# Graph attention: units grouped by four heads, exponentials while PSUM is evacuated, and attention scaled after its matmuls

**Profiler page.** One profiled execution on the slowest core, in us unless ns is written; L12 is line 12 of the kernel. 1 busy time (PEld: TensorE's weight loads), 2 busy tenths in 40 slices (PEclk: granted clock), 3 DMA queues, 4 the chain that ended last, 5 costly groups with the idle time before them and its releaser, 6 DMA issues.

```text
span 1258.3 us, 38971 instructions
## 1 busy us (share of the span) xinstructions
PE 1194.8 (95%) x13696; PEld 621.8 (49%) x13696; DVE 1097.4 (87%) x2346; ACT 1005.1 (80%) x1793; POOL 713.6 (57%) x651
## 2 busy tenths in 40 slices
PE   6899999999899998999989999899998999999988
PEld 4445554555445554455444555445554455544544
DVE  5798899988799888998879988899897998999995
ACT  3788788888688887888868888788787878888895
POOL 3577455674457645576445764557545575454553
PEclk9899999999899999999989999999998999999999
DMA  7541224313143131432314323153221531324201
GB/s 219 159 118 35 68 69 110 94 36 87 52 110 94 36 92 46 115 89 53 85 36 122 83 59 78 38 135 83 53 73 43 134 86 43 78 60 102 69 2 51
DMA packets 70347, 100.48 MB, mean 80 GB/s; under 512 B 10497, under 2 KB 36353, under 8 KB 70145
## 3 DMA queue, kind: packets, MB, share of 16 engines
q1 hardware_dynamic: 70144, 97.82, 29.7%
HBM read 22.28 MB, written 8.39 MB: 24 GB/s over the span
## 4 chain that ended last, share of the span: by engine, by line
PE 75%; DVE 10%; issue 8%; POOL 5%; SPq 1%; DMA 1%; DVEq 0%; ACT 0%; POOLq 0%; ACTq 0%
PE block_t L400 21%; PE scores L388 16%; PE parts L416 14%; PE prep L338 9%; PE prep L362 5%; PE prep L345 4%; DVE ring L536 4%; POOL ring L692 3%; PE prep L351 2%; DVE split L503 2%; DVE probs_t L550 2%; PE prep L332 1%; SPq L235 1%; POOL xh L215 1%; POOL res L700 1%
## 5 line engine op out<-in xcount | busy, mean ns | idle before, releaser
L692 POOL TENSOR_SCALAR ring<-ring,rowinv 128x1024 f32<-128x1024 f32 x512 | 574.3, 1124 | 511.9 <-DVE rowinv L542 499.3
L536 DVE CUSTOM_DVE_ANT_0 ring<-scores,mask 128x1024 f32<-128x1024 f32 x512 | 624.9, 1221 | 16.2 <-PE scores L388 3.7
L628 ACT ACTIVATE ring<-ring,rowmin 128x1024 f32<-128x1024 f32 x512 | 590.4, 1153 | 9.5 <-DVE rowmin L536 9.5
L400 PEld LDWEIGHTS block_t<-ident,ring 64*128 64x128 f32 x8192 | 299.4, 140 | 364.2 <-issue 357.2
L637 ACT COPY probs_t<-block_t 128x512 f32<-128x512 f32 x512 | 301.0, 588 | 207.2 <-PE block_t L400 205.4
L550 DVE COPY probs_t<-block_t 128x512 f32<-128x512 f32 x512 | 351.3, 686 | 114.3 <-PE block_t L400 109.5
L400 PE MATMUL block_t<-ident,ring 64*128 64x64 f32 x8192 | 368.8, 230 | 42.8 <-POOL ring L692 22.1
L388 PE MATMUL scores<-k,q 64*128 64x512 f32 x2048 | 370.9, 439 | 2.5 <-DVE rowmin L536 1.9
L416 PE MATMUL parts<-probs_t,v 128*32 128x512 f32 x2048 | 276.7, 613 | 0.8 <-DVE probs_t L550 0.8
L388 PEld LDWEIGHTS scores<-k,q 64*128 64x128 f32 x2048 | 161.7, 194 | 4.0 <-DVE rowmin L536 2.3
L628 ACT ACTIVATION_READ_ACCUMULATOR ring<-ring,rowmin 128x1 f32 x512 | 98.6, 193 | 0.0
(11 more groups left out here) (55 smaller groups left out, 431.4 us busy)
## 6 DMA issues: line engine op xcount, KB each, us to landing
q<-split SPq DMA_DIRECT2D x248, 128.0 KB, 2.7
k<-split SPq DMA_DIRECT2D x240, 128.0 KB, 2.8
xh<-in_x_dram SPq DMA_DIRECT2D x32, 256.0 KB, 3.6
res<-in_x_dram SPq DMA_DIRECT2D x32, 256.0 KB, 3.1
out_dram<-res SPq DMA_DIRECT2D x32, 256.0 KB, 2.1
mask<-in_adj_dram SPq DMA_DIRECT2D x8, 512.0 KB, 6.6
k<-ring SPq DMA_DIRECT2D x16, 128.0 KB, 2.8
q<-ring SPq DMA_DIRECT2D x8, 128.0 KB, 2.6
```

The costliest lines, as they stand in the source:

```text
L400: mm = pe.transpose(block_t[r][:, t * QP:(t + 1) * QP], ring[rows, u % RING, t * P:(t + 1) * P], ident[rows, rows])
L536: dve.tensor_tensor_reduce(ring[:, slot, :], scores[u % 2][:, :], mask[:, half * QT + qt, :], 1.0, 3.4e38, ALU.add, ALU.min, rowmin[:, slo ...
L628: act.activation(ring[:, slot, :], ring[:, slot, :], ACT.Exp, bias=rowmin[:, slot:slot + 1], scale=-1.0, accum_out=rowsum[:, slot:slot + 1 ...
L692: pool.tensor_scalar(ring[:, slot, :], ring[:, slot, :], rowinv[:, slot:slot + 1], 1.0, ALU.mult, ALU.mult).then_inc(probs_ready, 1)
```

**Starting point.**

| what | value |
|---|---|
| median of 3 runs | 1259.44 us (1258.87 to 1259.61) |
| profiled execution, its own time | 1260.05 us |
| its span | 1258.3 us |
| granted TensorE clock, mean | 0.985 of full speed |
| TensorE busy | 1194.8 us, 95% |
| VectorE busy | 1097.4 us, 87% |
| ScalarE busy | 1005.1 us, 80% |
| GpSimd busy | 713.6 us, 57% |
| chain that ended last | PE 75%, DVE 10%, issue 8%, POOL 5% |

**Computes.**

```python
def _L0_gnn_ref(x, adj, Wq, bq, Wk, bk, Wv, bv, Wo, bo):
    B, N, D, H = (4, 1024, 256, 8)
    HD = D // H
    b, n, d = x.shape
    q = (x @ Wq + bq).reshape(b, n, H, HD)
    k = (x @ Wk + bk).reshape(b, n, H, HD)
    v = (x @ Wv + bv).reshape(b, n, H, HD)
    scores = jnp.einsum('bqhd,bkhd->bhqk', q, k) / jnp.sqrt(jnp.float32(HD))
    scores = scores + (1.0 - adj)[None, None, :, :] * -1000000000.0
    attn = jax.nn.softmax(scores, axis=-1)
    out = jnp.einsum('bhqk,bkhd->bqhd', attn, v).reshape(b, n, d)
    return out @ Wo + bo
h = jnp.maximum(_layernorm(x, axis=-1), 0.0)
x = x + _L0_gnn_ref(h, adj, ...)
```

**Patch.** Units are ordered so that the four heads of one tile of queries follow each other; such four units are a group, 16 in a batch. The four PSUM banks for blocks, parts and projections become two pairs, `work[0]` and `work[1]`. ScalarE alone evacuates the transposed blocks, both banks in one instruction. For heads 0 and 2 of a group the exponential is taken before the transposes, as it was; for heads 1 and 3 GpSimd subtracts the minimum and the exponential is taken in the evacuation. The division of the probabilities is gone: TensorE multiplies the unscaled exponentials with the values, makes the rows' sums in the same layout beside it (for heads 0 and 2 from the sums of ScalarE, for heads 1 and 3 from three GpSimd additions that fold the keys), and VectorE multiplies the attention by the inverse. The item "s" is gone. TensorE's order in a group is: transposes and scores four times, then the group's whole projection, then the attention of the group before.

```diff
-    PREP = [("q", 1, (1, 3), 0), ("s", 3, (5,), -1), ("k", (1, 0), (7, 9), 0), ("o", (1, 0), (11, 12), -1),
...
+    EARLY = (0, 2)
+    LATE = (1, 3)
+    PREP = [[("q", 1, 0)], [("o", (1, 0), -1)], [("k", (1, 0), 0)], [("k", (1, 1), 0)],
+            [("q", 2, 0)], [("o", (1, 1), -1)], [("v", (1, 0), 0)], [("v", (1, 1), 0), ("h", 0, 1)],
+            [("q", 3, 0), ("h", 1, 1)], [("k", (0, 0), 1), ("h", 2, 1)], [("q", 0, 1), ("h", 3, 1)], [("k", (0, 1), 1)],
+            [("v", (0, 0), 1)], [("v", (0, 1), 1)], [("o", (0, 0), 0)], [("o", (0, 1), 0)]]
...
-            return u // (HALVES * CU), u // CU % HALVES, u // QT % HG, u % QT
+            return u // (HALVES * CU), u // CU % HALVES, u % HG, u // HG % QT
...
+            def attend(b, n):
+                g = n // (GROUPS // G)
+                wait_for(pe, block_taken, U * b + HG * (n + 1))
+                wait_for(pe, v_ready, nth(b, "v", (g, 1)))
+                for t in range(TILES):
+                    for j in range(HG):
+                        pe.matmul(work[1][j * HD:(j + 1) * HD, 0, 0:P], v_sb[g][:, t, j * HD:(j + 1) * HD],
+                                  probs_t[:, n % 2 * HG + j, :, t, :], start=(t == 0), stop=(t == TILES - 1))
+                wait_for(pe, sums_added, len(LATE) * (GROUPS * b + n + 1))
+                wait_for(pe, exp_ready, len(EARLY) * (GROUPS * b + n + 1))
+                for j in range(HG):
+                    if j in EARLY:
+                        slot = (HG * n + j) % SUMS
+                        mm = pe.matmul(work[1][j * HD:(j + 1) * HD, 1, 0:P],
+                                       rowsum[:, slot:slot + 1].broadcast_to([P, HD]), ident[:, :], start=True, stop=True)
+                    else:
+                        mm = pe.matmul(work[1][j * HD:(j + 1) * HD, 1, 0:P], ones[:, :],
+                                       key_sum[:, n % 2, j, :, :], start=True, stop=True)
+                mm.then_inc(attended, 1)
...
+                for n in range(GROUPS):
+                    u = HG * n
+                    wait_for(pe, block_taken, U * b + u, apart=True)
+                    if n > 0 or not first:
+                        for what, arg, off in prep_of(n - 1, first, last) if n > 0 else prep_of(GROUPS - 1, False, False):
+                            prep_bank_free(b + off - (n == 0), what, arg, apart=True)
+                    transposes(b, u)
+                    score_ahead(u + AHEAD)
+                    wait_for(pe, attn_ready, GROUPS * b + n - 1, apart=True)
+                    transposes(b, u + 1)
+                    score_ahead(u + AHEAD + 1)
+                    wait_for(pe, block_taken, U * b + u + 1, apart=True)
+                    transposes(b, u + 2)
+                    score_ahead(u + AHEAD + 2)
+                    wait_for(pe, block_taken, U * b + u + 2, apart=True)
+                    transposes(b, u + 3)
+                    score_ahead(u + AHEAD + 3)
+                    wait_for(pe, block_taken, U * b + u + 3)
+                    for what, arg, off in prep_of(n, first, last):
+                        prep_product(b + off, what, arg, h_bank if what == "h" else product_bank)
+                    wait_for(pe, block_taken, U * b + u + 4)
+                    if n > 0:
+                        attend(b, n - 1)
+                    elif not first:
+                        attend(b - 1, GROUPS - 1)
...
+            def scale_attention(b, n):
+                wait_for(dve, attended, GROUPS * b + n + 1)
+                dve.reciprocal(sum_inv[:, :], work[1][:, 1, 0:P]).then_inc(inv_ready, 1)
+                wait_for(dve, inv_ready, GROUPS * b + n + 1)
+                dve.tensor_tensor(attn_t[:, n // QT, n % QT * P:(n % QT + 1) * P], work[1][:, 0, 0:P], sum_inv[:, :],
+                                  ALU.mult).then_inc(attn_ready, 1)
...
             def take_block(b, u):
+                j = u % HG
+                wait_for(act, block_ready, 2 * (U * b + u + 1))
+                wait_for(act, attended, GROUPS * b + u // HG - 1)
+                dst = probs_t[:, u % (2 * HG), :, :, :].rearrange("p r t q -> p r (t q)")
+                if j in EARLY:
+                    act.copy(dst, work[WORK_OF[j]][:, :, :]).then_inc(block_taken, 1)
+                else:
+                    act.activation(dst, work[WORK_OF[j]][:, :, :], ACT.Exp).then_inc(block_taken, 1)
...
+                    for j in range(HG):
+                        take_block(b, u + j)
+                    exponential_ahead(u + HG + EARLY[0])
+                    for what, arg, off in prep_of(n, first, last):
+                        prep_out(b + off, what, arg, h_bank if what == "h" else product_bank)
+                    exponential_ahead(u + HG + EARLY[1])
...
+            def shift(b, u):
+                wait_for(pool, masked_ready, U * b + u + 1, apart=True)
+                slot = u % RING
+                pool.tensor_scalar(ring[:, slot, :], ring[:, slot, :], rowmin[:, slot:slot + 1], -1.0,
+                                   ALU.subtract, ALU.mult).then_inc(shifted_ready, 1)
+
+            def add_up(b, u):
+                done = len(LATE) * (GROUPS * b + u // HG) + LATE.index(u % HG) + 1
+                wait_for(pool, block_taken, U * b + u + 1)
+                of = probs_t[:, u % (2 * HG), :, :, :]
+                pool.tensor_tensor(pair_sum[:, :, :, :], of[:, :, 0:QT, :], of[:, :, QT:TILES, :],
+                                   ALU.add).then_inc(pairs_added, 1)
+                wait_for(pool, pairs_added, done)
+                pool.tensor_tensor(quad_sum[:, :, :, :], pair_sum[:, :, 0:2, :], pair_sum[:, :, 2:4, :],
+                                   ALU.add).then_inc(quads_added, 1)
+                wait_for(pool, quads_added, done)
+                pool.tensor_tensor(key_sum[:, u // HG % 2, u % HG, :, :], quad_sum[:, :, 0, :], quad_sum[:, :, 1, :],
+                                   ALU.add).then_inc(sums_added, 1)
```

More of the change, by code:

```diff
@@ L47, in graph_attention @@
     U = CHUNKS * CU
+    GROUPS = U // HG
     QUARTERS = N // 256
@@ L78, in graph_attention @@
                   ("q", 2): 7, ("q", 3): 8},
-           "s": {c: c + 1 for c in range(CHUNKS)},
            "v": {(0, 0): 1, (0, 1): 2, (1, 0): 3, (1, 1): 4},
@@ L88, in nth, with prep_of @@
         return 4 * b + NTH[what][arg]
[L90 to L101, removed]
+    def prep_of(n, first, last):
+        return [(w, a, off) for w, a, off in PREP[n]
+                if not (first and (off < 0 or off == 0 and (w, a) in FIRST) or last and off > 0)]
     def wait_for(eng, semaphore, count, apart=False):
@@ L139, in graph_attention @@
         ident = sb("ident", [P, P])
-        rowmin, rowsum, rowinv = (sb(n, [P, RING]) for n in ("rowmin", "rowsum", "rowinv"))
+        rowmin = sb("rowmin", [P, RING])
+        rowsum = sb("rowsum", [P, SUMS])
         stats = sb("stats", [P, QUARTERS, 2, 6])
@@ L146, in graph_attention @@
         scores = [ps(f"scores_{i}", [P, N]) for i in range(2)]
[L147 to L151, removed]
+        work = [ps(f"work_{i}", [P, 2, QH]) for i in range(2)]
+        product_bank, h_bank = work[0][:, 0, :], work[0][:, 1, :]
+        first_banks = [work[i][:, r, :] for i in range(2) for r in range(2)]
+        last_banks = dict(zip(AFTER, (work[0][:, 0, :], work[0][:, 1, :])))
+        WORK_OF = (0, 1, 0, 1)
         adj_loaded = [sem(f"adj_loaded_{i}") for i in range(TILES)]
@@ L163, in graph_attention @@
         xn_ready = sem("xn_ready")
-        product = {"h": sem("h_product"), "qk": sem("qk_product"), "v": sem("v_product"), "o": sem("o_product"),
-                   "s": sem("s_product")}
+        product = {"h": sem("h_product"), "qk": sem("qk_product"), "v": sem("v_product"), "o": sem("o_product")}
         h_ready, hi_ready, split_ready, v_ready, y_ready = (
@@ L175, in graph_attention @@
         exp_ready = sem("exp_ready")
-        inv_ready = sem("inv_ready")
[L177 to L181, removed]
+        shifted_ready = sem("shifted_ready")
+        block_ready = sem("block_ready")
+        block_taken = sem("block_taken")
+        pairs_added, quads_added, sums_added = sem("pairs_added"), sem("quads_added"), sem("sums_added")
+        attended = sem("attended")
+        inv_ready = sem("inv_ready")
         attn_ready = sem("attn_ready")
@@ L336, in prep_product @@
                     w = wq_sb if what == "q" else wk_sb
-                    for c in range(i * G // count, (i + 1) * G // count):
-                        mm = pe.matmul(bank[:, :], w[:, c, g * P:(g + 1) * P], h_t[:, c, half * QH:(half + 1) * QH],
+                    wait_for(pe, h_ready, nth(b, "h", 2 * half + 1))
+                    for c in range(G):
+                        mm = pe.matmul(bank, w[:, c, g * P:(g + 1) * P], h_t[:, c, half * QH:(half + 1) * QH],
                                        start=(c == 0), stop=(c == G - 1))
@@ L341, in prep_product @@
                     g, half = arg
-                    for t in range(i * QT // count, (i + 1) * QT // count):
```

(191 more changed lines are left out.)

69 lines of the change are left out of this document (29 added, 40 removed), and 6 rows, old and new, of the table PREP.

**Estimate beforehand.** TensorE was taken to bound the kernel; attention 0.35 us dearer per group, less part of 0.4 us of gaps, net about 0.1 us over 128 groups, some 13 us more: 1272 us, range 1215 to 1325.

**Outcome.** The edit cost 41.9% of the run time.

| | kernel before | changed kernel |
|---|---|---|
| median of the runs timed together | 1259.53 us | 1788.51 us (1787.86 to 1789.21) |
| ratio to the kernel before | | 1.4192, 95% interval 1.4165 to 1.4219 |
| span of the profiled execution | 1258.3 us | 1787.1 us |
| TensorE busy | 1194.8 us, 95% | 1322.9 us, 74% |
| GpSimd busy | 713.6 us, 57% | 1705.3 us, 95% |

What follows compares the result with a forecast made beforehand.

Steps and rivals of the forecast that it cites:

- slower as the likelier side: Whole kernel: slower by over 0.2% had chance 0.57, faster by over 0.2% 0.38, within 0.2% 0.05.
- dearer attention matmuls: TensorE's attention per group: 64 matmuls of 128 columns plus 8 for sums, 2.6 us, 0.35 more than 2.25.
- the term for GpSimd: GpSimd per group: three additions for every second block, at 1290 ns for 512 elements, about 8.4 us, just under TensorE's.
- TensorE's 9.7: TensorE in the kernel before: four units take about 9.7 us, of which 0.4 are gaps.
- the way to the other side that was named: TensorE: 128-column matmuls run by their columns and gaps vanish, 0.3 us less in each of 128 groups, 1220 us.
- the 0.4 us of gaps a group: TensorE's gaps per four units: short waits stay in the score phases, and part of the 0.4 us goes.
- Two other forecasts: ScalarE takes blocks of 1024 in about 1.1 us, by the 588 ns of 512; VectorE's mask takes 1.22 us.
- the 40 ns of a transpose: TensorE's attention: at 40 ns each, like the short transposes, the 72 matmuls take 2.9 us; by columns alone 2.3.

**Why the prediction was wrong.**

The prediction was 1272 us, range 1215 to 1325, with slower as the likelier side. The side was right, but by luck: it was forecast for dearer attention matmuls, and these came out cheaper. The size, 1788.51 us, was missed by far.

**The main cause.** GpSimd's shift, a subtraction of each row's minimum and a multiplication by -1 over 1024 elements, takes 3.71 us and not the 1.12 us of the division that it resembles. With 256 shifts that is 948.9 us of GpSimd's time. GpSimd was busy for 95% of the 1787.1 us and held 85% of the chain. Written as a multiplication by -1 and an addition of the minimum, the same shift took 1.12 us and the kernel 1285.53 us; this one is called the kernel with the quick shift from here on. In the kernel before, with its first operation changed from mult to subtract and nothing else, the division took 3.72 us in place of 1.12 and the kernel 2065.38 us. With the slow shift kept and the additions over the keys left out, the changed kernel took 1311.32 us: what counts is GpSimd's sum for a group.

**The step that failed** was the term for GpSimd, "a group costs it about 8.4 us, just under TensorE's". The prediction names in it only the additions, by the 1290 ns of a bias addition, and neither the shift nor its price. The 8.4 come out if each shift costs 1.12 us, like the division, each head's three additions 2.5 and the rest of the group about 1.2; that reading is worked out afterwards. The additions were near enough: 1278 ns for the first, of 512 elements, and 2.47 us for the three. The shift was 2.6 us too small twice a group, 5.2 us, and the 8.4 become 13.6; 13.3 were measured. With the quick shift GpSimd was busy 1047.2 / 128 = 8.2 us a group, so the shift was the whole of the miss. As GpSimd had been put just under TensorE's 9.7, the error moved what sets the end.

**The profile of before had the price.** Three scalar instructions ran on GpSimd there, and the profile of before lists them so (busy us, mean ns of one):

```profile
L692 POOL TENSOR_SCALAR ring<-ring,rowinv 128x1024 f32<-128x1024 f32 x512 | 574.3, 1124 | 511.9 <-DVE rowinv L542 499.3 <-issue 11.6
L215 POOL TENSOR_SCALAR xh<-xh,moments,rstd 128x256 f32<-128x256 f32 x56 | 68.0, 1220 | 6.1 <-POOL rstd L686 5.7 <-DVE rowinv L542 0.4
...
L705 POOL TENSOR_SCALAR mask<-mask 128x1024 f32<-128x1024 f32 x8 | 8.5, 1068 | 5.7 <-DMA mask<-in_adj_dram 5.3
```

L692 is mult, mult and L705 add, mult: 1.0 to 1.1 ns an element. L215, the normalisation, is subtract, mult, the very pair of the shift: 1220 ns for 256 elements, 4.8 ns each. Four times its length gives an estimate of 4.9 us for the shift; 3.71 came out. The prediction doesn't use the row, though it is the only one of the three with the operation in question.

**TensorE's part was sized somewhat too high.** The prediction put the attention in 128-column matmuls, with the sums, at 2.6 us a group against 2.25 before. In the kernel with the quick shift, at a clock near the old one (0.976 of full speed against 0.985), the chain has 1.88 or 1.89 us for the 64 matmuls in most groups and 0.27 for the 8 of the sums, about 2.15. A whole product for the queries or keys came to 1.91 us where two halves had taken 2.12, and one for the values to 1.98 where two halves had taken 2.18. TensorE was busy 1148.3 us there, 46.5 less than before. So of the way to the other side that was named (matmuls that run by their columns, and gaps that vanish, 1220 us) the first half came true.

**The gaps didn't vanish, they grew.** The prediction expected part of the 0.4 us of gaps a group to go. With the quick shift TensorE idled 1281.0 - 1148.3 = 132.7 us, against 63.5 before. The largest part, 53.3 us in 106 waits (there are 128 groups), is a wait that the prediction didn't name: VectorE inverts 128 sums (0.96 us) and scales (0.29 us) before the banks are free for the next group's second transposes, which come after only 1.2 us of other TensorE work. With a copy of 0.29 us in the inversion's place, which leaves the division out, the wait was 2.3 us and the kernel took 1251.53 us, 0.9925 of the kernel before. That the kernel with the quick shift, at 1285.53 us, lies close to the 1272 predicted is in part two errors that cancel: too much for matmuls, too little for waits.

**Two other forecasts held.** ScalarE takes a block of 1024 in 1.01 to 1.03 us (1.1 predicted) and masks stayed at 1.22.

What stays open: of the 132.7 us of idle TensorE in the kernel with the quick shift only the wait for the scaling was tested; the waits at results' additions (18.2 us) and at spread keys (9.2 us) are read from the trace alone. Why GpSimd is slow at a subtraction isn't shown by any run, only that it is; a single addition on it, and the normalisation written without its subtraction, weren't measured.

**What to carry to other kernels.**

Price an instruction from a row with the same engine, the same kind of instruction and the same operation; two rows of like shape differed here by 3.3 times through one word. When a change moves work to an engine that was 57% busy, price every piece of it and look for an odd row on that engine, above all where its new sum comes close to that of the engine that sets the pace. On GpSimd avoid the subtraction where the result can be had without one, here `-x + a` as mult, add in place of (x - a) times -1. Where a group's result is finished in the banks that the next group needs, count the finishing chain against the work that lies in between.

**What the runs showed of the hardware.**

- GpSimd's scalar instruction over 128 x 1024 fp32: mult, mult 1124 ns; mult, add 1123 ns; add, mult with two constants 1068 ns; a single subtract 2844 ns; subtract, mult 3707 and 3718 ns. The last hardly varied in the changed kernel, 3695 to 3722 ns over 256 of them, whatever ran beside it. The Trainium skill (GPSIMD Engine Reference, section "4.1 Engine selection") says that GpSimd takes elementwise work with one input at roughly line rate. The pairs without a subtraction agree, with 1.0 to 1.1 ns an element where VectorE's mask took 1.2; those with one, at 2.8 and 3.6, don't, and there the measurement decides.
- VectorE's reciprocal of 128 elements from PSUM took 957 ns, a copy of the same elements 290 ns. The Trainium skill (VectorE: DVE Perf Modes, section "First, the fixed hardware budget") says that the reciprocal divides iteratively with a repeat count of 8; it gives no time, and no run here shows the repeats, only that the reciprocal took 3.3 times as long as the copy.
- 64 matmuls of 128 columns, in four strips of 32 columns of the array, took 1.9 us in the kernel with the quick shift, 30 ns each, less than the 40 ns of a transpose that the prediction had as its upper bound.
